# Moving the emptying of a shared PSUM bank behind two other copies on ScalarE

## The chip, the cores and the metric

The kernel runs on one core of one Trainium2 chip. The metric is device time in microseconds, from launch to the end. Five engines work side by side, each on an instruction list of its own and in that list's order: TensorE (PE in the profile; its weight loads are shown apart as PEld), VectorE (DVE), ScalarE (ACT), GpSimd (POOL) and SyncE (SP), which only issues DMAs. They meet through semaphores: an instruction can wait until a counter has reached a value, and can raise one when it is done.

## The reference, cut to what matters

The input is 16 sequences of 256 tokens with 256 features. A first block (norms, a gated fold, an FFN) makes x1. Then comes attention with 16 heads of 64 features, and after it a mixture of 8 experts. The change touches the attention alone, which is this:

```python
shift = jax.nn.silu(t) @ W_ada.T + b_ada
h = _ln(x, ln1_g, ln1_b) + shift
qkv = (h @ Wqkv.T).reshape(b, n, 3, H, HD)
q = _ln(qkv[:, :, 0].transpose(0, 2, 1, 3), qn_g, qn_b)
k = _ln(qkv[:, :, 1].transpose(0, 2, 1, 3), kn_g, kn_b)
v = qkv[:, :, 2].transpose(0, 2, 1, 3)
scores = jnp.einsum('bhnd,bhmd->bhnm', q, k) / jnp.sqrt(jnp.float32(HD))
attn = jax.nn.softmax(scores, axis=-1)
o = jnp.einsum('bhnm,bhmd->bhnd', attn, v)
o = o.transpose(0, 2, 1, 3).reshape(b, n, H * HD)
x = x + o @ Wout.T
gate = jax.nn.softmax(tok @ Wgate.T, axis=-1)
```

## The kernel before, in words

The program has three stages one after the other: `first_block`, `attention` and `experts`. In `attention` every engine runs a Python-unrolled `steps(step)`: t goes from -2 to 17, and step t works on the scores of sequence t while it prepares sequences t+1 and t+2 and finishes sequences t-1 and t-2. Each step has eight places, s = 0 to 7, one for each pair of heads. Nothing is scheduled automatically: the order of each engine's instructions is the order of the code, and the waits are written by hand.

Products that need more than fp32r's precision are done three times with operands that are split into a high and a low part (`qT_h` and `qT_l`, and so on). ScalarE makes the high part by a copy into fp32r, VectorE or GpSimd the low one by a subtraction.

**At place s TensorE does**, in this order (L1213 to L1236): `scores` of pair s (12 issues of two 256-column products, L1092); `transposes` of the probabilities of pair s-1 (L1104) into the banks `pT_bank`; `fill(t, 2s)`; two `chunk`s of the q, k, v projection where there are any (L147, 12 products of 512 columns, at s = 0, 1, 4, 5, 6, 7), or the output projection (at s = 2, 3); `fill(t, 2s+1)`; and `values` of pair s-1 (L1119), which multiplies the transposed probabilities with v.

**A fill** is a small job that goes through one PSUM bank, `tr` = banks[0]. TensorE transposes something into it, and ScalarE's `empty` copies it out with a scale and a bias. The table `TR_FILLS` gives each step 16 slots, two for each place: x2 in slot 1, h in slot 2, gates in slot 3, and the eight qk blocks (normed q and k of sequence t+1) in slots 5, 7, 8, 9, 10, 11, 12 and 13. As there is one bank, each fill waits in `tr_free` until the fill before it has been emptied: `fill(t, 11)`, say, waits for the `out_qk` that `empty` raised after slot 10. Slot 1 to 3 do the same with `out_x2`, `out_h` and `out_gates`. For t = 14 alone the last qk block moves from slot 13 to slot 14. A qk fill is L1185, emptied by L1271; h is L1181, emptied by L1265 in two instructions into `aT` (rowsT in the profile); gates is L1195, emptied by L1278.

**At place s ScalarE does**, in this order (L1307 to L1348): empty slot 2s-1; copy o_h out (L1317); the exponentials `exps` of pair s (L1247, four instructions, each with a short read of its sum), which wait for `shift`, the minimum that VectorE takes over the scores (L1474); empty slot 2s, if there is one; copy the even half of the transposed probabilities, `pT`, out of its bank (L1332), for which `values` of that pair waits; `high_parts` (L1304), high parts of qk blocks that have been emptied: one at s = 3 and 4, two at s = 5, 6 and 7; and the copies of the two chunks out of their banks (L1298 for v, L1291 with L1293 for q and k).

Even slots in use are thus 2 (h, s = 1), 8, 10 and 12 (qk, s = 4, 5, 6), and 14 at t = 14. At t = 14 and s = 7 the order was already another one, by the variable `late`: there the emptying of slot 14 stood behind seven of the high parts.

Of the kernel before, what the change touches and what calls it, by code (L numbers as in the profile page):

```python
# [40 lines left out]
def live(b):  # L41

    return not isinstance(b, int) or 0 <= b < NB


def wait(eng, sem, per, b, n):


    if n <= 0:
        b, n = b - 1, n + per  # L50
    if live(b):
        eng.wait_ge(sem, b * per + n)
# [815 lines left out]
PAIRS = H // 2  # L868
# [16 lines left out]
def pair_at(t, s, lag, odd):  # L885

    return (t, s - lag, odd) if s >= lag else (t - 1, s - lag + PAIRS, 1 - odd)
# [6 lines left out]
LAST_NEAR = NB - 2, 5  # L894
# [9 lines left out]
def taken_at(t, s, odd):  # L904

    if t == NB:
        return [(t - 1, q, 1 - odd) for q in {0: (PAIRS - 3, PAIRS - 2), 2: (PAIRS - 1,)}.get(s, ())]
    before = (t, s - 1) if s > 0 else (t - 1, PAIRS - 1)
    return [(b, q, odd if b == t else 1 - odd) for b, q, _ in values_at(*before, 0)]
# [9 lines left out]
def fill_at(t, i):  # L919

    if i < 0:
        t, i = t - 1, i + 2 * PAIRS
    for name, j, slot in TR_FILLS:
        if slot == LATE_FILL and t == LAST_NEAR[0]:
            slot += 1
        if slot == i:
            return t + TR_LAG[name], name, j
    return -1, None, 0


def attention(nc, exponent, weights, rows_of, banks, ident, x1_rows, hbias, cols, x2_rows, logit, out, a, halves, sbuf, sems):
# [4 lines left out]
    s = ExitStack()  # L936
    with s:
# [29 lines left out]
        def first(b):  # L967

            return isinstance(b, int) and b == 0
# [7 lines left out]
        def fill_bank(b):  # L977

            return score_bank[0] if b >= NB - 2 else tr

        def closing(b):

            return isinstance(b, int) and b == NB - 1

        def o_at(q, its):

            return q + 2 * its if q < 2 else q + 2
# [5 lines left out]
        def values_bank(b, q):  # L993

            return (chunk_bank[1] if late(b, q) and q % 2 == 0 else o_bank)[:, 0:T]
# [8 lines left out]
        def block_of(parts, j, its):  # L1004

            e = QK_ORDER[j]
            part = parts[e % QKC // 2]
            at = 4 + 4 * its if e % 2 else 0
            return part[:, at:at + 4, e // QKC * P:(e // QKC + 1) * P]

        def raw_block(j):

            return raw[:, QK_ORDER[j], :].rearrange("p (m n) -> p m n", m=4)
# [23 lines left out]
        with nc.Block() as block:  # L1037
# [202 lines left out]
            def _(act):  # L1240
# [10 lines left out]
                def seeds(b, n):  # L1251
                    wait(act, rooted, 2 * TT, b, 2 * n + 1)
                    nc.scalar.activation(logs[:, :], ssq[:, n, :], ACT.Ln).then_inc(seeded, 1)
                    wait(act, seeded, 2 * TT, b, 2 * n + 1)
                    wait(act, normed, 8, b - 1, (n + 1) * QKC)
                    nc.scalar.activation(rq[:, n, :], logs[:, :], ACT.Exp, scale=-0.5).then_inc(seeded, 1)

                def empty(b, name, j, its):
                    if name is None or not live(b) or name == "h" and first(b):
                        return  # L1260
                    if name == "h":
                        wait(act, tr_h, 1, b, 1)
                        wait(act, a_lo, 1, b - 1, 1)
                        for k in range(KT):
                            last = nc.scalar.activation(aT[:, k, :], tr[:, k * T:(k + 1) * T], ACT.Identity,  # L1265
                                                        bias=hbias[:, k, bass.ds(b, 1)], scale=cols[:, LN1_G + k:LN1_G + k + 1])
                        last.then_inc(out_h, 1)
                    if name == "qk":
                        wait(act, tr_qk, 8, b, j + 1)
                        g = QN_G if QK_ORDER[j] % QKC < 2 else KN_G  # L1270
                        nc.scalar.activation(raw_block(j), tr[:, :].rearrange("p (m n) -> p m n", m=4), ACT.Identity,  # L1271
                                             bias=cols[:, g + 1:g + 2], scale=cols[:, g:g + 1]).then_inc(out_qk, 1)
                    if name == "x2":
                        wait(act, tr_x2, 1, b, 1)
                        nc.scalar.activation(x2T[:, :, :].rearrange("p k n -> p (k n)"), fill_bank(b)[:, :], ACT.Copy).then_inc(out_x2, 1)
                    if name == "gates":
                        wait(act, tr_gates, 1, b, 1)
                        nc.scalar.activation(logit[:, bass.ds(b * TT, TT), :], fill_bank(b)[:, 0:TT * E].rearrange("p (n e) -> p n e", n=TT), ACT.Copy).then_inc(out_gates, 1)  # L1278

                def projected(b, n):  # L1280
                    wait(act, tr_proj, TT, b, n + 1)
                    wait(act, tr_gates, 1, b - 1, 1)
                    nc.scalar.activation(proj[:, n, :], proj_bank(b, n)[:, 0:D], ACT.Copy).then_inc(out_proj, 1)
# [16 lines left out]
                def high_parts(t, s, js, odd):  # L1300
                    for j in js:
                        if live(t + 1) and HIGH_PAIR[j] == s:
                            wait(act, out_qk, 8, t + 1, j + 1)
                            nc.scalar.activation(block_of((qT_h, kT_h), j, 1 - odd), raw_block(j), ACT.Copy).then_inc(qk_hi, 1)  # L1304

                def step(t, odd):
                    for s in range(PAIRS):  # L1307
                        if not closing(t) and not closing(t - 1):
                            if s - 1 in PROJ_PAIRS and live(t - 1):
                                projected(t - 1, PROJ_PAIRS.index(s - 1))  # L1310
                            empty(*fill_at(t, 2 * s - 1), 1 - odd)
                        for b, q, its in taken_at(t, s, odd):
                            if live(b):
                                wait(act, pv_done, PAIRS, b, q + 1)
                                if q in (0, 2):
                                    wait(act, tr_proj, TT, b - (2 if q == 0 else 1), TT)
                                nc.scalar.activation(o_h[:, o_at(q, its), :], values_bank(b, q), ACT.Copy).then_inc(o_hi, 1)  # L1317
                        if closing(t) or closing(t - 1):
                            empty(*fill_at(t, 2 * s - 1), 1 - odd)
                        for n in range(TT):  # L1320
                            if live(t + 1) and s == SEED_PAIR[n]:
                                seeds(t + 1, n)
                        late = t == LAST_NEAR[0] and s == PAIRS - 1
                        if live(t):
                            exps(t, s)
                        if not late:
                            empty(*fill_at(t, 2 * s), 1 - odd)
                        b, q, _ = pair_at(t, s, 1, odd)
                        if live(b):
                            wait(act, pT_done, H, b, 2 * q + 1)  # L1330
                            wait(act, pv_done, PAIRS, b, q - 1)
                            nc.scalar.activation(pT[q % 2 * 2][:, :, :].rearrange("p m n -> p (m n)"), pT_bank[0][:, :], ACT.Copy).then_inc(pT_act, 1)  # L1332
                        high_parts(t, s, range(7 if late else 8), odd)
                        if late:
                            empty(*fill_at(t, 2 * s), 1 - odd)
                            high_parts(t, s, (7,), odd)
                        for c, j in chunks_at(t, s):
                            if live(c):
                                chunk(c, j, odd)
                        if closing(t) and s in PROJ_PAIRS:  # L1340
                            projected(t - 1, PROJ_PAIRS.index(s))
                        for q in range(4):
                            if t == -1 and s == WOUT_HIGH_PAIR[q]:
                                nc.scalar.activation(flat(wo_h[:, :, :])[:, q * 512:(q + 1) * 512], flat(o_raw)[:, q * 512:(q + 1) * 512], ACT.Copy).then_inc(wo_hi, 1)
                        if live(t) and s == PIECE_PAIRS[0]:
                            wait(act, ew_piece, 32, t, 16)
                            wait(act, ew_stored, 32, t - 1, 32)
                            nc.scalar.activation(ew_h[:, :], ew_raw[:, :], ACT.Copy).then_inc(ew_piece, 8)  # L1348
                steps(step)

            @block.gpsimd
# [768 lines left out]
```

## Time and profile before

| | us |
|---|---|
| time, median of 3 runs | 1434.52 (1434.29 to 1436.28) |
| the profiled execution's own time | 1434.52 |
| its span | 1432.7 |
| PE busy, share of the span | 1374.8, 96% |
| ACT busy | 1038.2, 72% |
| DVE busy | 970.0, 68% |
| POOL busy | 911.8, 64% |

The time is the device's whole time, and the span is the part of it from the first to the last recorded instruction, so 1.8 us lie around the span. `first_block` ends and the attention begins, in overlap, near 340 us of the span; the attention ends near 1165 us, and one step of it is 51 us long. A busy share is an average over the three stages; the stretch of a stage is to be read by itself.

The table's PE figure counts products whose ends are modelled, so that neighbours overlap in it. The starts are what the rows below are read by.

### The profile page before, as it was taken

What the parts mean: (1) busy time and instruction counts of PE and PEld (TensorE: products, weight loads), DVE (VectorE), ACT (ScalarE), POOL (GpSimd) and SP (SyncE); (2) the same over time, 40 slices, a digit from 0 to 9 for tenths busy, and PEclk for the clock granted to TensorE, in tenths of its full rate; (3) what the DMA queues carried; (4) which work ended last, traced back from release to release, by engine and by line L of the source; (5) the groups of instructions that cost most, each with busy time, mean ns of one, the idle gap of its engine ahead of it and who ended that gap; (6) DMA issues with size and microseconds to landing.
All of it is one profiled execution on the core that took longest, in us unless ns stands there. A gap on an engine that the chain in (4) does not pass through costs nothing. (4 is left out here: it accounts for less than half of the span.)

```text
span 1432.7 us, 30456 instructions
## 1 busy us (share of the span) xinstructions
PE 1374.8 (96%) x10795; PEld 1180.7 (82%) x10795; DVE 970.0 (68%) x2250; ACT 1038.2 (72%) x2762; POOL 911.8 (64%) x855
## 2 busy tenths in 40 slices
PE   7799999997899999999999999999999988999996
PEld 6799999995678887887887788788878777889896
DVE  5876677654776676676667667766756568678763
ACT  5566666565898899889889888988988732476662
POOL 2576666652678768867877876786787620354643
PEclk9899999999999999999999999999999999999999
DMA  5342222111100100110110010011011046145522
GB/s 159 116 126 67 68 67 70 53 39 30 38 9 31 53 23 31 53 45 9 52 46 29 32 53 32 23 53 45 9 45 46 30 148 253 44 105 155 137 34 30
DMA packets 61638, 89.04 MB, mean 62 GB/s; under 512 B 6144, under 2 KB 50992, under 8 KB 58800
## 3 DMA queue, kind: packets, MB, share of 16 engines
q1 hardware_dynamic: 53232, 75.82, 16.3%
q0 software_dynamic: 6144, 8.39, 3.6%
q10 hardware_dynamic: 2112, 2.88, 0.6%
q8 instruction: 87, 1.43, 0.4%
q14 instruction: 63, 0.52, 0.1%
HBM read 61.90 MB, written 25.18 MB: 61 GB/s over the span
## 5 line engine op out<-in xcount | busy, mean ns | idle before, releaser
L1373 POOL TENSOR_TENSOR prob<-prob,share_p 128x512 f32<-128x512 f32 x256 | 271.3, 1066 | 192.9 <-DVE share_p L1480 191.4
L1474 DVE TENSOR_REDUCE shift<-bank 128x2 f32<-128x512 f32 x256 | 164.7, 685 | 213.1 <-PE bank L1092 213.1
L1247 ACT ACTIVATE prob<-bank,shift 128x256 f32<-128x256 f32 x512 | 236.9, 486 | 83.2 <-DVE shift L1474 83.1
L147 PE MATMUL bank<-wqkv_h,rowsT_h 128*128 128x512 f32 x384 | 158.7, 413 | 2.8 <-PEq L311 1.7
L147 PE MATMUL bank<-wqkv_h,rowsT_l 128*128 128x512 f32 x384 | 151.5, 394 | 0.0
L147 PE MATMUL bank<-wqkv_l,rowsT_h 128*128 128x512 f32 x384 | 151.0, 393 | 0.0
L1119 PE MATMUL bank<-pT,landing 128*64 128x256 f32 x1024 | 138.8, 392 | 3.7 <-ACT pT L1332 3.7
L1104 PE MATMUL bank<-ident,prob 128*128 128x128 f32 x1024 | 140.2, 280 | 1.2 <-POOL prob L1373 1.0
L1361 POOL TENSOR_TENSOR landing<-landing,rq 128x512 f32<-128x512 f32 x128 | 131.1, 1045 | 8.4 <-DVE rq L1428 8.4
L1104 PEld LDWEIGHTS bank<-ident,prob 128*128 128x128 f32 x1024 | 109.6, 141 | 19.4 <-issue 1.2
L1247 ACT ACTIVATION_READ_ACCUMULATOR prob<-bank,shift 128x1 f32 x512 | 111.1, 217 | 0.0
L1271 ACT ACTIVATE landing<-bank,cols 128x512 f32<-128x512 f32 x128 | 102.5, 801 | 4.4 <-PE bank L1185 2.9
L640 POOL TENSOR_TENSOR hid_l<-hid,hid_h 128x512 fp32r<-128x512 f32 x64 | 86.2, 1357 | 30.6 <-ACT hid_h L536 29.9
L532 ACT ACTIVATE hid<-bank,cols 128x256 f32<-128x256 f32 x128 | 53.3, 470 | 68.0 <-PE bank L147 68.0
L1119 PEld LDWEIGHTS bank<-pT,landing 128*64 128x64 f32 x1024 | 62.1, 136 | 45.0 <-issue 15.7
L1291 ACT ACTIVATE landing<-bank 128x512 f32<-128x512 f32 x128 | 83.7, 654 | 9.3 <-PE bank L147 9.2
L1092 PEld LDWEIGHTS bank<-kT_h,qT_h 64*128 64x128 f32 x512 | 48.0, 184 | 49.1 <-issue 45.0
L1505 DVE COPY pT<-bank 128x512 f32<-128x512 f32 x128 | 88.0, 687 | 0.5 <-issue 0.3
L1092 PE MATMUL bank<-kT_h,qT_h 64*128 64x256 f32 x512 | 85.6, 331 | 1.8 <-ACT prob L1247 1.3
L1470 DVE TENSOR_REDUCE ssq<-raw_sq 128x8 f32<-128x512 f32 x128 | 85.8, 672 | 1.3 <-ACT raw_sq L1293 0.8
L147 PEld LDWEIGHTS bank<-wqkv_h,rowsT_h 128*128 128x128 f32 x384 | 72.9, 190 | 16.4 <-issue 2.4
L147 PEld LDWEIGHTS bank<-wqkv_h,rowsT_l 128*128 128x128 f32 x384 | 72.5, 189 | 15.6
(324 smaller groups left out, 4579.4 us busy)
## 6 DMA issues: line engine op xcount, KB each, us to landing
landing<-in_fc1s SPq DMA_DIRECT2D x6, 1024.0 KB
landing<-in_fc2s SPq DMA_DIRECT2D x6, 1024.0 KB
rows<-in_x SPq DMA_DIRECT2D x16, 256.0 KB, 2.9
xT<-in_xT SPq DMA_DIRECT2D x16, 256.0 KB, 2.7
x_again<-in_x SPq DMA_DIRECT2D x16, 256.0 KB, 2.7
x_rows<-x SPq DMA_DIRECT2D x16, 256.0 KB, 3.1
rows<-x_rows SPq DMA_DIRECT2D x16, 256.0 KB, 3.1
x<-x_rows SPq DMA_DIRECT2D x16, 256.0 KB, 2.9
```

The source lines that it names most:

```text
L147: last = nc.tensor.matmul(out, a, b, start=(n == 0), stop=(n == 3 * len(ks) - 1))
L640: nc.gpsimd.tensor_tensor(hid_l[:, 2 * g:2 * g + 2, :], hid[:, 2 * g:2 * g + 2, :], hid_h[:, 2 * g:2 * g + 2, :].bitcast(F32), ALU.subtrac ...
L1092: mm = nc.tensor.matmul(score_bank[side][:, n * T:(n + 1) * T], q[r, at, n * P:(n + 1) * P], k[r, at, :], start=(i == 0), stop=(i == 2))
L1104: last = nc.tensor.transpose(pT_bank[side][:, m * T + n * P:m * T + (n + 1) * P], prob[q % 2 * 2 + side][:, n, m * P:(m + 1) * P], ident[: ...
L1119: last = nc.tensor.matmul(values_bank(b, q)[side * HD:(side + 1) * HD, :], v[its][:, m, h * HD:(h + 1) * HD], pT[q % 2 * 2 + side][:, m, : ...
L1247: last = nc.scalar.activation(prob[at][:, n, :], score_bank[side][:, n * T:(n + 1) * T], ACT.Exp, bias=shift[:, at, n:n + 1], scale=-1.0, ...
L1271: nc.scalar.activation(raw_block(j), tr[:, :].rearrange("p (m n) -> p m n", m=4), ACT.Identity, bias=cols[:, g + 1:g + 2], scale=cols[:, g ...
L1361: nc.gpsimd.tensor_tensor(part, part, rq[:, n, c * 8:(c + 1) * 8].unsqueeze(2).to_broadcast([P, 8, HD]), ALU.mult).then_inc(normed, 1)
L1373: nc.gpsimd.tensor_tensor(prob[at][:, :, :], prob[at][:, :, :], share[:, at, :].unsqueeze(2).to_broadcast([P, TT, T]), ALU.mult).then_inc( ...
L1470: nc.vector.tensor_reduce(ssq[:, n, c * 8:(c + 1) * 8], raw_sq[c % 2][:, :].rearrange("p (h d) -> p h d", h=8), AX, ALU.add).then_inc(summ ...
L1474: nc.vector.tensor_reduce(shift[:, s % 2 * 2 + side, :], score_bank[side][:, :].rearrange("p (n m) -> p n m", n=TT), AX, ALU.min).then_inc ...
L1505: nc.vector.tensor_copy(pT[q % 2 * 2 + 1][:, :, :].rearrange("p m n -> p (m n)"), pT_bank[1][:, :]).then_inc(pT_dve, 1)
```

## The change

On ScalarE the call `empty(*fill_at(t, 2 * s), 1 - odd)` is moved. It stood between the exponentials and the copy of pT, and now stands behind the copy of pT and the high parts, in all steps and places. At t = 14, s = 7 the order stays what it was. No instruction is added or removed, and the other four engines' code is the same.

```diff
-                        late = t == LAST_NEAR[0] and s == PAIRS - 1
                         if live(t):
                             exps(t, s)
-                        if not late:
-                            empty(*fill_at(t, 2 * s), 1 - odd)
                         b, q, _ = pair_at(t, s, 1, odd)
                         if live(b):
                             wait(act, pT_done, H, b, 2 * q + 1)
                             wait(act, pv_done, PAIRS, b, q - 1)
                             nc.scalar.activation(pT[q % 2 * 2][:, :, :].rearrange("p m n -> p (m n)"), pT_bank[0][:, :], ACT.Copy).then_inc(pT_act, 1)
+                        late = t == LAST_NEAR[0] and s == PAIRS - 1
                         high_parts(t, s, range(7 if late else 8), odd)
+                        empty(*fill_at(t, 2 * s), 1 - odd)
                         if late:
-                            empty(*fill_at(t, 2 * s), 1 - odd)
                             high_parts(t, s, (7,), odd)
                         for c, j in chunks_at(t, s):
                             if live(c):
```

ScalarE's list at place s = 5 of a step, before the change. The copy of slot 10 is the first L1271, that of slot 11 the second.

```order
L1247 ACTIVATE prob,denom<-bank,shift 128x256 x4
L1271 ACTIVATE landing<-bank,cols 128x512
L1332 ACTIVATE pT<-bank 128x512
L1304 ACTIVATE kT_h<-landing 128x4x128 x2
L1298 ACTIVATE landing<-bank 128x512 x2
L1271 ACTIVATE landing<-bank,cols 128x512
L1317 ACTIVATE o_h<-bank 128x256
```

The same place after the change, where L1332 has become L1329:

```order
L1247 ACTIVATE prob,denom<-bank,shift 128x256 x4
L1329 ACTIVATE pT<-bank 128x512
L1304 ACTIVATE kT_h<-landing 128x4x128 x2
L1271 ACTIVATE landing<-bank,cols 128x512
L1298 ACTIVATE landing<-bank 128x512 x2
L1271 ACTIVATE landing<-bank,cols 128x512
L1317 ACTIVATE o_h<-bank 128x256
```

The first L1271 has gone behind three instructions. At s = 6 it is the same with one qT_h and one kT_h, at s = 4 with one high part. At s = 1 the h fill has only pT to go behind. ScalarE's list there, before:

```order
L1247 ACTIVATE prob,denom<-bank,shift 128x256 x4
L1265 ACTIVATE rowsT<-bank,hbias,cols 128x256 x2
L1332 ACTIVATE pT<-bank 128x512
L1291 ACTIVATE landing<-bank 128x512
L1293 ACTIVATE raw_sq<-bank 128x512
```

and after, with the pair of L1265 moved by one place:

```order
L1247 ACTIVATE prob,denom<-bank,shift 128x256 x4
L1329 ACTIVATE pT<-bank 128x512
L1265 ACTIVATE rowsT<-bank,hbias,cols 128x256 x2
L1291 ACTIVATE landing<-bank 128x512
L1293 ACTIVATE raw_sq<-bank 128x512
```

TensorE's list, which is the same in both kernels, from an odd-slot fill on, with the semaphores that each instruction waits for. First stands the fill, then the values of a pair, then the scores of the next place and the first of its transposes:

```order
L1185 MATMUL bank<-ident,landing 128x128 [waits out_qk,normed]
L1185 MATMUL bank<-ident,landing 128x128 x3
L1119 MATMUL bank<-pT,landing 64x256 [waits o_lo,pT_dve,pT_act]
L1119 MATMUL bank<-pT,landing 64x256 x3
L1092 MATMUL bank<-kT_h,qT_h 128x256 [waits exped]
L1092 MATMUL bank<-kT_h,qT_h 128x256
L1092 MATMUL bank<-kT_l,qT_h 128x256 x2
L1092 MATMUL bank<-kT_h,qT_l 128x256 x2
L1092 MATMUL bank<-kT_h,qT_h 128x256 x2
L1092 MATMUL bank<-kT_l,qT_h 128x256 x2
L1092 MATMUL bank<-kT_h,qT_l 128x256 x2
L1104 MATMUL bank<-ident,prob 128x128 [waits shared,pT_dve,pT_act]
```

Nothing moved in it. `out_qk` is raised by L1271 for the fill before, and `pT_act` by the copy of pT.

## Rows read from the trace of the kernel before

**Rows 1.** Busy time in stretches; columns: from:to, length, engines, PEclk, DMA share, GB/s.
```profile
702.20:753.20 51.00, 51.00 (x393) 41.20 (x392) 35.26 (x81) 44.63 (x128) 38.79 (x37) 1.00 0.12 38
346.90:350.90 4.00, 4.00 (x12) 3.23 (x11) 2.07 (x4) 1.89 (x3) 2.44 (x3) 0.50 0.00 0
374.20:1165.00 790.80, 782.55 (x6065) 628.96 (x6064) 534.52 (x1221) 679.19 (x1952) 592.41 (x550) 1.00 0.11 36
```

**Rows 2.** Waits of PE over the span: total us, times, longest.
```profile
PE bank L1119 <- ACT pT L1332: 3.7, 3, 1.8
PE bank L1185 <- ACT landing L1271: 3.7, 3, 1.7
```

**Rows 3.** Timeline of ACT, s = 5: start, length, instruction, idle before.
```profile
700.78 0.79 ACT L1271 ACTIVATE landing<-bank,cols 128x512 f32<-128x512 f32 x1
701.44 0.61 ACT L1332 ACTIVATE pT<-bank 128x512 f32<-128x512 f32 x1
...
702.96 1.11 ACT L1298 ACTIVATE landing<-bank 128x512 f32<-128x512 f32 x2
...
705.53 0.47 ACT L1247 ACTIVATE prob<-bank,shift 128x256 f32<-128x256 f32 x1 [0.53 <-DVE shift L1474]
```

**Rows 4.** Timeline of PE, end of s = 5.
```profile
702.25 0.60 PE L1185 MATMUL bank<-ident,landing 128*128 128x128 f32 x4
702.78 1.08 PE L1119 MATMUL bank<-pT,landing 128*64 128x256 f32 x8
```

**Rows 5.** Timelines of ACT and PE, s = 6.
```profile
707.34 0.79 ACT L1271 ACTIVATE landing<-bank,cols 128x512 f32<-128x512 f32 x1
...
709.52 0.62 ACT L1291 ACTIVATE landing<-bank 128x512 f32<-128x512 f32 x1
...
708.82 0.60 PE L1185 MATMUL bank<-ident,landing 128*128 128x128 f32 x4
```

**Rows 6.** Timelines of ACT and PE, s = 4, and ACT's start of s = 5.
```profile
746.85 1.11 ACT L1298 ACTIVATE landing<-bank 128x512 f32<-128x512 f32 x2
...
749.95 0.47 ACT L1247 ACTIVATE prob<-bank,shift 128x256 f32<-128x256 f32 x1 [1.05 <-DVE shift L1474]
...
746.66 0.60 PE L1185 MATMUL bank<-ident,landing 128*128 128x128 f32 x4
```

**Rows 7.** Timelines of ACT and PE, s = 1.
```profile
725.76 1.03 ACT L1265 ACTIVATE rowsT<-bank,hbias,cols 128x256 f32<-128x256 f32 x2
726.66 0.62 ACT L1332 ACTIVATE pT<-bank 128x512 f32<-128x512 f32 x1
727.13 0.63 ACT L1291 ACTIVATE landing<-bank 128x512 f32<-128x512 f32 x1
...
727.23 0.95 PE L1195 MATMUL bank<-wgate,proj 128*128 128x8 f32 x8
```

**Rows 8.** Timelines of PE and ACT in step t = -1.
```profile
343.77 0.80 PE L1185 MATMUL bank<-ident,landing 128*128 128x128 f32 x4 [1.72 <-ACT landing L1271]
346.38 1.09 PE L1185 MATMUL bank<-ident,landing 128*128 128x128 f32 x4 [1.81 <-POOL landing L1361]
...
353.34 0.63 PE L1185 MATMUL bank<-ident,landing 128*128 128x128 f32 x4 [1.01 <-ACT landing L1271]
...
358.21 0.63 PE L1185 MATMUL bank<-ident,landing 128*128 128x128 f32 x4 [1.01 <-ACT landing L1271]
...
352.42 0.77 ACT L1271 ACTIVATE landing<-bank,cols 128x512 f32<-128x512 f32 x1
```

**Rows 9.** Timelines of PE and ACT in step t = 0: values that wait for pT.
```profile
374.53 1.08 PE L1119 MATMUL bank<-pT,landing 128*64 128x256 f32 x8 [0.21 <-ACT pT L1332]
384.98 1.08 PE L1119 MATMUL bank<-pT,landing 128*64 128x256 f32 x8 [1.77 <-ACT pT L1332]
...
384.32 0.61 ACT L1332 ACTIVATE pT<-bank 128x512 f32<-128x512 f32 x1
```

**Rows 10.** Timeline of PEld, end of s = 5.
```profile
702.01 0.59 PEld L1185 LDWEIGHTS bank<-ident,landing 128*128 128x128 f32 x4
```

## The prediction

> **What bounds the kernel now.** I read the busy time in stretches first. Over one step of the attention, 51.00 us long, PE is busy for all 51.00 at its full clock, while ACT has 44.63 of 51, DVE 35.26 and POOL 38.79 [rows 1]. Over the whole attention PE's busy time is 782.55 of 790.80 us [rows 1]. So this stage lasts as long as PE's list does. A copy on ACT costs nothing in itself, but what makes PE stand still for a moment is paid in full, as there is no idle time into which it could fall. The list of waits comes next: it shows how much of PE's time another engine's copies take now. The two kinds that the change touches sum to 3.7 us each, three times each [rows 2]. The reader should see from this how little there is to win: even if every wait of the values for pT went away, it would be 3.7 us. Last I read the timelines of ACT and PE side by side at the four places where an even slot is in use, since a move of a copy is read from who wants its bank next, and when.
>
> **The change, part by part.** Nothing is added or removed; ACT's sum of work before the chunk copies stays. Two things move: pT and the high parts come earlier, and the emptying of the bank comes later.
>
> What comes earlier. pT is done 0.66 us sooner at s = 4, 5, 6 (from 701.44 back to 700.78, [rows 3]) and 0.90 us sooner at s = 1 (726.66 to 725.76, [rows 7]). Its reader on PE, the values, stands behind the odd fill in PE's list. At s = 5 the values start at 702.78 right behind their fill, with no idle shown [rows 4], so nothing is won there. Of the three waits for pT one is at a place where the order changes: at 374.53, t = 0, s = 1, with 0.21 us [rows 9]. That one goes: -0.2 us. The one at 384.98 (s = 3, the other long one is its twin at s = 2) has no even fill ahead of it and stays. The high parts come earlier too, but their readers are subtractions on POOL and DVE that PE doesn't wait for at these places: 0.
>
> What comes later. At s = 5 the copy of slot 10 starts at 700.78, and its successor begins 0.66 us later (701.44). Behind pT and two high parts it would start 0.66 us ahead of the chunk copy, which stays at 702.96 because the same work stands ahead of it [rows 3]: 702.30, which is 1.52 us later than now. PE wants the bank for slot 11 at 702.25 [rows 4]. How long after the copy's start a waiting fill begins is shown in step t = -1, where it did wait: copy at 352.42, fill at 353.34, 0.92 us [rows 8]. So the fill would begin at 703.22, and PE stands still for 0.97 us. At s = 6: chunk copy 709.52, moved copy 708.86, fill 709.78 instead of 708.82 [rows 5]: 0.96 us. At s = 4 there is one high part only: 746.85, 746.19, 747.11 instead of 746.66 [rows 6]: 0.45 us. At s = 1 the next user is the gates fill at 727.23. The pair of h copies takes 0.90 us to the next start, so it would begin at 726.23, end 1.03 later at 727.26 [rows 7], and with the 0.15 us that lie between the end of a copy (352.42 + 0.77 = 353.19) and the fill that waited for it (353.34, [rows 8]) the gates begin at 727.41: 0.18 us.
>
> Do these stalls add up over places and steps? Behind the waiting fill in PE's list stand the values, then the scores of the next place. ACT's exponentials wait for these: at the start of s = 5 ACT was idle for 1.05 us before them [rows 6] and at s = 6 for 0.53 us [rows 3], released by VectorE's minimum over the scores. So the exponentials move with PE, all copies behind them too, and the next place meets the same conflict in full. PE's odd fill stands behind the chunks, so the chunks themselves are not late and their copies on ACT only gain room. Odd slots are emptied at the start of the next place, where nothing changes.
>
> How often: the trace repeats these rows in every step, within 0.02 us. s = 4 and s = 5 have the conflict for t = 0 to 14, 15 times; s = 6 for t = 0 to 13, 14 times, since at t = 14 the last fill is in slot 14 behind the next scores. For s = 1 there must be both h and gates, t = 2 to 13, 12 times. In step -1 there are no exponentials ahead of the empties, and ACT waits for PE there; it does the high parts in that wait, and I count 0. At the end of step 14 I expect a few tenths either way and count 0.
>
> Sum: 15 x 0.45 = 6.8; 15 x 0.97 = 14.5; 14 x 0.96 = 13.4; 12 x 0.18 = 2.2; less 0.2. That is 36.7 us. The profiled execution took 1434.52 us, which is also the median of the runs, so the forecast is 1471.2 us.
>
> Its bounds. What isn't seen is the length of the handover in the full stream. The shortest is that from pT to the values: 384.32 + 0.61 = 384.93 to 384.98, 0.05 us instead of 0.15 [rows 9]. 0.10 less at each of 56 places makes 5.6 us less: 1465.6. On the other side, the weight load of the fill now starts at 702.01, 0.24 us ahead of its first product at 702.25 [rows 10, 4], hidden under the chunk's last product. If that whole lead were laid open behind the wait at the 44 places of s = 4, 5 and 6, it would be 10.6 us more: 1481.8. I take the value between, since it comes from the same pair of instructions.
>
> PE's clock. In step -1 two idle times of 1.72 and 1.81 us, 2.6 us apart, were followed by a stretch of 4.0 us at half the clock (0.50, that is 1.2 instead of 2.4 GHz) [rows 8, 1]. Two of 1.01 us, at 353.34 and 358.21, were followed by none: the four transposes behind each took 0.63 us, against 1.09 us for those at 346.38 [rows 8]. The stalls that I expect have 0.97 us, 6.6 us apart, and resemble the latter. By the Trainium skill, TensorE: Matmul & The Clock Gate, section "A second HAM failure mode: psum-queue depth-cycling", a kernel that cycles through PSUM banks can leave PE idle for such short and frequent moments between groups of products that the clock gate swings between its two levels. By that rule the clock would fall here too, and the third rival below would hold; the two waits of 1.01 us speak against it.
>
> **The rivals.**
> - The stalls are partly absorbed. If ACT did not follow PE from place to place, the delay of s = 4 would already give the bank's copy at s = 5 room, and only the largest of the three would be paid in each step. That makes 15 x 0.97 + 12 x 0.18 = 16.7, less 0.2: 1451.0 us. For it speaks that ACT is busy for 44.63 of 51 us [rows 1] and so not far from being a bound itself. Against it stand the 1.05 and 0.53 us of idle time at exactly the two places that matter.
> - Not slower. The fill finds its bank empty in time, and what is left is the earlier pT. The one wait that goes is 0.21 us: 1434.3 us; with all waits of the values for pT gone it would be 3.7 us [rows 2], 1430.8 us. The point from which it decides is the slack of the fill: the copy ends at 701.57 [rows 3] and the fill starts at 702.25 [rows 4], 0.68 us, and a delay of up to that, less the handover of 0.15 us, is free. The delay is 1.52 us. So this needs a copy that starts 1 us sooner than the list allows.
> - The clock falls. If after the stalls of s = 5 and 6 each step has one stretch of some 4 us at half rate as in [rows 1], it costs half of that, 2 us, in 15 steps: 30 us on top, 1501 us.
>
> **How the numbers follow.** Forecast 0.83; partly absorbed 0.07; clock 0.05; not slower 0.05. The forecast's bounds are 1465.6 and 1481.8; with a little room below for places that don't repeat, the range is 1464 to 1481, and what lies outside are the rivals and the thin end of the forecast. A measurement of this kernel can tell 0.2%, 2.9 us, from no change. All cases but not slower are slower by more than that: 0.95. Not slower splits into same 0.03 and faster 0.02.
>
> **What would show it.** In the profile after, PE's waits should have a row L1185 <- ACT landing L1271 with about 47 entries (44 and the three of now, as far as these stay) and some 35 us in total with a longest near 1.7, and a row L1195 <- ACT rowsT with 12 entries and 2 us. ACT's copy of slot 10 should start 1.5 us after its exponentials end, not at once. The step should be 53.4 to 53.6 us long instead of 51, and PE's idle time in the attention should grow from 8 to about 45 us. The clock should stay at 1.00 in all of the attention. The wait of 0.21 at t = 0 should be gone. The forecast is wrong if PE shows no wait at these fills, if the stall at s = 5 is much below that at s = 6, or if products inside the steps take twice the time.

## The result and the profile after

The changed kernel takes 1472.39 us (median of 4 runs, 1471.24 to 1474.55), against 1434.4 us for the kernel before on the same chip. The ratio is 1.0264, with a 95% interval of 1.0246 to 1.0282: slower by 38 us. The forecast was 1471.2 us, in a range of 1464 to 1481. The profiled execution took 1470.9 us, of which 1469.1 are its span, 36.4 more than before.

The page's first section of the kernel after:

```profile
PE 1384.1 (94%) x10795; PEld 1174.2 (80%) x10795; DVE 961.7 (65%) x2250; ACT 1045.2 (71%) x2762; POOL 913.1 (62%) x855
```

The same instructions ran. The busy times of the five engines have each moved by less than 10 us (TensorE's from 1374.8 to 1384.1), and the span has grown by 36.4. In the view of busy time by stretches, the attention and one step of it (columns as in [rows 1]):

```profile
374.20:1200.00 825.80, 790.73 (x6046) 622.17 (x6044) 523.80 (x1214) 684.56 (x1948) 591.52 (x550) 1.00 0.11 34
702.20:755.97 53.77, 51.78 (x394) 40.88 (x394) 34.54 (x81) 45.07 (x129) 38.74 (x36) 1.00 0.11 35
```

One step is now 53.77 us long. TensorE is idle for 2.0 of them as the view shows it, where it had no idle time in [rows 1]. The clock stays at 1.00. TensorE's waits, where [rows 2] had 3.7 and 3.7 us:

```profile
PE bank L1185 <- ACT landing L1271: 32.3, 48, 1.7
...
PE bank L1119 <- ACT pT L1329: 3.5, 2, 1.8
```

So the wait of a fill for the bank that ScalarE has yet to empty went from 3 times to 48, and one of the three waits for pT is gone. Of the 48, 44 are at s = 4, 5 and 6, three were there before, and one is the fill at the end of t = 14. ScalarE at s = 5, in the kernel after (timeline; start, length, instruction), answers to [rows 3]:

```profile
716.45 0.61 ACT L1329 ACTIVATE pT<-bank 128x512 f32<-128x512 f32 x1
716.93 1.17 ACT L1304 ACTIVATE kT_h<-landing 128x512 fp32r<-128x512 f32 x2
717.97 0.80 ACT L1271 ACTIVATE landing<-bank,cols 128x512 f32<-128x512 f32 x1
718.63 1.11 ACT L1298 ACTIVATE landing<-bank 128x512 f32<-128x512 f32 x2
...
722.22 0.47 ACT L1247 ACTIVATE prob<-bank,shift 128x256 f32<-128x256 f32 x1 [1.23 <-DVE shift L1472]
...
743.46 0.61 ACT L1329 ACTIVATE pT<-bank 128x512 f32<-128x512 f32 x1
743.94 1.04 ACT L1265 ACTIVATE rowsT<-bank,hbias,cols 128x256 f32<-128x256 f32 x2
```

and TensorE's fills in slots 9, 11 and 13, the gates, and slot 9 of the next step, answer to [rows 4 to 7], with the weight loads (PEld) of one fill and of the gates:

```profile
711.33 0.63 PE L1185 MATMUL bank<-ident,landing 128*128 128x128 f32 x4 [0.32 <-ACT landing L1271]
...
718.91 0.63 PE L1185 MATMUL bank<-ident,landing 128*128 128x128 f32 x4 [0.79 <-ACT landing L1271]
718.88 0.42 PEld L1185 LDWEIGHTS bank<-ident,landing 128*128 128x128 f32 x4 [1.18 <-issue]
719.47 1.08 PE L1119 MATMUL bank<-pT,landing 128*64 128x256 f32 x8
...
726.49 0.63 PE L1185 MATMUL bank<-ident,landing 128*128 128x128 f32 x4 [0.84 <-ACT landing L1271]
...
745.13 1.03 PE L1195 MATMUL bank<-wgate,proj 128*128 128x8 f32 x8
745.10 0.97 PEld L1195 LDWEIGHTS bank<-wgate,proj 128*128 128x128 f32 x8 [0.44 <-issue]
...
765.10 0.63 PE L1185 MATMUL bank<-ident,landing 128*128 128x128 f32 x4 [0.32 <-ACT landing L1271]
```

The copy at 717.97 starts 1.52 us behind its old place, which was where pT's copy starts now (716.45), and the fill follows 0.94 us behind it, at 718.91. The reader should take the cost from starts, not from the idle times in brackets. From the fill of s = 4 to that of s = 5 it is now 7.58 us (711.33 to 718.91), and from there to s = 6 again 7.58. Before, s = 5 to 6 was 6.57 (702.25 to 708.82 in [rows 4, 5]). So a stall costs 1.01 us where its bracket says 0.79 or 0.84. From slot 13 to the gates it is 18.64 instead of 18.41, from the gates to slot 9 19.97 instead of 19.43 ([rows 5 to 7]), and no bracket stands at the gates at all. The brackets count from the modelled end of the product before, and its last part, 0.17 us or so, lies behind the next one's start when nothing waits.

Following the starts of TensorE's products through the whole attention gives the ledger. In it each stall has the same size in every step, within 0.02 us:

| place | per stall, us | times | us |
|---|---|---|---|
| s = 4 | 0.49 | 15 | 7.4 |
| s = 5 | 1.02 | 15 | 15.3 |
| s = 6 | 1.01 | 14 | 14.1 |
| gates, s = 1 | 0.27 | 12 | 3.2 |
| t = 0, s = 1, pT earlier | -0.28 | 1 | -0.3 |
| end of t = 14 and start of t = 15 | -0.4 | 1 | -0.4 |

The sum is 39.3 us. The rest of the difference of the spans lies outside: the after trace is 1.0 us ahead before the first moved place of t = 0 is reached, and its last stage is some 1.9 us shorter. The experiments below, e7 aside, show starts of the first scores between 0.8 us ahead of the kernel before's and 1.9 us behind it, in kernels whose first block is the same, so I take the first of these for a difference between executions. The second is not explained by anything shown here: the last stage's code is the same too.

### The profile page after: what moved, and what is told of

It is laid out like the page before. It is cut to its first block and busy times, and to the rows that moved or that the text cites. A ratio compares the mean times of both kernels' runs of the same rounds, so it can differ in the third digit from the quotient of the medians.

```text
span 1469.1 us, 30456 instructions
## 1 busy us (share of the span) xinstructions
PE 1384.1 (94%) x10795; PEld 1174.2 (80%) x10795; DVE 961.7 (65%) x2250; ACT 1045.2 (71%) x2762; POOL 913.1 (62%) x855
## 5 line engine op out<-in xcount | busy, mean ns | idle before, releaser
L1104 PE MATMUL bank<-ident,prob 128*128 128x128 f32 x1024 | 140.4, 280 | 0.5 <-POOL prob L1371 0.5
L1104 PEld LDWEIGHTS bank<-ident,prob 128*128 128x128 f32 x1024 | 109.6, 141 | 18.6 <-POOL prob L1371 1.0
L1185 PE MATMUL bank<-ident,landing 128*128 128x128 f32 x512 | 79.2, 278 | 34.5 <-ACT landing L1271 32.3
L1247 ACT ACTIVATION_READ_ACCUMULATOR prob<-bank,shift 128x1 f32 x512 | 105.2, 206 | 0.0
L1271 ACT ACTIVATE landing<-bank,cols 128x512 f32<-128x512 f32 x128 | 102.8, 803 | 2.1 <-PE bank L1185 0.6
L532 ACT ACTIVATE hid<-bank,cols 128x256 f32<-128x256 f32 x128 | 53.4, 471 | 68.2 <-PE bank L147 68.2
L1185 PEld LDWEIGHTS bank<-ident,landing 128*128 128x128 f32 x512 | 58.0, 142 | 53.8 <-issue 48.5
```

What stands on the lines that cost most here:

```text
L1104: last = nc.tensor.transpose(pT_bank[side][:, m * T + n * P:m * T + (n + 1) * P], prob[q % 2 * 2 + side][:, n, m * P:(m + 1) * P], ident[: ...
L1185: last = nc.tensor.transpose(tr[:, m * P:(m + 1) * P], raw_block(j)[:, m, :], ident[:, :])
L1247: last = nc.scalar.activation(prob[at][:, n, :], score_bank[side][:, n * T:(n + 1) * T], ACT.Exp, bias=shift[:, at, n:n + 1], scale=-1.0, ...
```

## The experiments

Each was timed against the kernel before on the same chip. The diffs of e1, e3, e5 and e8 are against the kernel before, those of e2, e4, e6 and e7 against the kernel after.

**e1: only the h copy moved.**

```diff
-                        if not late:
+                        if not late and not (s == 1):
                             empty(*fill_at(t, 2 * s), 1 - odd)
...
                         high_parts(t, s, range(7 if late else 8), odd)
+                        if not late and (s == 1):
+                            empty(*fill_at(t, 2 * s), 1 - odd)
```

> The kernel before, with only the h copy (s = 1) moved behind the copy of pT; the qk copies of s = 4, 5, 6 stay where they were. Bank theory (a late copy makes the next fill on TensorE wait, and every such wait is paid in full): 12 steps have gates behind h and lose what the profile after shows there, 0.20 + 0.07 us each, 3.2 us; less 0.3 us won at t = 0: 1437.3 us. Rival, the cost at the other places comes from the h copy too (through rowsT): a good part of the 38 us, over 1445 us. Rival, no effect, since TensorE shows no idle time before the gates fill in the kernel after: 1434.1 us.

Measured: 1437.41 us, ratio 1.0021 (1.0011 to 1.0030), 2.8 us more. The starts of the scores step up by 0.27 us in each of t = 2 to 13 and by nothing else, behind 0.28 us won at t = 0. There is no row L1195 <- ACT rowsT among the waits, and yet the 3 us are there. That is what the bank theory asks for, at a stall that the list of waits doesn't show.

**e2: behind pT, ahead of the high parts.**

```diff
                         late = t == LAST_NEAR[0] and s == PAIRS - 1
+                        if not late:
+                            empty(*fill_at(t, 2 * s), 1 - odd)
                         high_parts(t, s, range(7 if late else 8), odd)
-                        empty(*fill_at(t, 2 * s), 1 - odd)
+                        if late:
+                            empty(*fill_at(t, 2 * s), 1 - odd)
                         if late:
                             high_parts(t, s, (7,), odd)
```

> All even-slot copies stand behind pT but ahead of the high parts. Bank theory: the copy at s = 5 would start at 701.26 and free the bank at 702.18, just before TensorE wants it at 702.25; so no wait at s = 4, 5 and 6, and only the h places cost: 1437.3 us. Rival, every delay of the copy costs its own length (0.48 us at 44 places) whether or not there is slack: 1434.4 + 21 + 3 = 1458 us. The two differ by 21 us.

Measured: 1438.28 us, ratio 1.0024 (1.0013 to 1.0036). ScalarE and TensorE at s = 5 in its timelines:

```profile
704.41 0.80 ACT L1271 ACTIVATE landing<-bank,cols 128x512 f32<-128x512 f32 x1
...
706.12 1.11 ACT L1298 ACTIVATE landing<-bank 128x512 f32<-128x512 f32 x2
...
705.44 0.60 PE L1185 MATMUL bank<-ident,landing 128*128 128x128 f32 x4
```

The copy is 0.48 us late, as pT's copy now has its old place (703.93), and the fill has no wait: it was wanted 1.03 us behind the copy's start and needs 0.92 to 0.94. Up to there the delay is free, as forecast, and the rival (20 us more) is out. What was lost at s = 4, 5 and 6 came with the high parts; the 3 to 4 us that are left fit the gates' 12 stalls.

**e6: behind pT and one high part.**

```diff
-                        high_parts(t, s, range(7 if late else 8), odd)
-                        empty(*fill_at(t, 2 * s), 1 - odd)
+                        js = [j for j in range(7 if late else 8) if HIGH_PAIR[j] == s]
+                        high_parts(t, s, js[:1], odd)
+                        if not late:
+                            empty(*fill_at(t, 2 * s), 1 - odd)
+                        high_parts(t, s, js[1:], odd)
+                        if late:
+                            empty(*fill_at(t, 2 * s), 1 - odd)
```

> The even-slot copy behind pT and one high part only; the second high part of s = 5 and 6 stands behind it. Bank theory: all three places now lose what s = 4 lost, 0.49 us: 44 x 0.49 + 12 x 0.27 - 0.3 = 24.5 us, 1458.9 us. Between behind pT alone (no loss at these places) and behind two high parts (1.02 us), so the cost should begin at a threshold of slack and then grow by the 0.52 us of each copy. Rival, a fixed price for a fill that has to wait at all: as in the kernel after at s = 5 and 6, 1472 us.

Measured: 1458.01 us, ratio 1.0162 (1.0146 to 1.0177), 0.9 us from the expectation. Its waits:

```profile
PE bank L1185 <- ACT landing L1271: 16.9, 47, 1.7
```

All three places now step up by 0.49 or 0.50 us. With no, one and two high parts ahead of the copy a place loses 0, 0.49 and 1.02 us. That is a threshold, and behind it the loss grows as the delay does, by about the 0.52 us of one more copy; there is no fixed price for a wait.

**e3: only s = 5 moved** (as e1, with `s == 5`).

> Only the copy of s = 5 is moved behind pT and the high parts, 15 places. Bank theory with full addition: 15 x 1.02 us, 1449.7 us, with TensorE waits of 0.8 us before L1185 and none elsewhere in the steps. Rival, absorption (the stalls of s = 4, 5 and 6 share one delay, and the 38 us are not made of three parts): one place alone would cost nearly what a whole step lost, 2.5 us each, 1472 us, or, if the next places catch up, nearly nothing.

Measured: 1451.69 us, ratio 1.0122 (1.0107 to 1.0138), 17 us. In the starts each of the 15 steps has one rise of 1.01 us, at s = 5, and nothing over 0.05 us at its other places. That is the same size as in the kernel after, where s = 4 stalls ahead of it and s = 6 behind it. So the stalls add up, and absorption is out. Another 0.35 us are lost once, in t = 0, s = 3, which the edit doesn't touch. The timeline of PE there, and a stretch of it (columns as in [rows 1]):

```profile
379.09 1.08 PE L1119 MATMUL bank<-pT,landing 128*64 128x256 f32 x8 [1.77 <-ACT pT L1332]
...
381.37 1.97 PE L1104 MATMUL bank<-ident,prob 128*128 128x128 f32 x8
383.13 1.00 PE L1185 MATMUL bank<-ident,landing 128*128 128x128 f32 x4
384.66 1.08 PE L1119 MATMUL bank<-pT,landing 128*64 128x256 f32 x8 [0.54 <-ACT pT L1332]
...
380.50:383.90 3.40, 3.40 (x22) 3.06 (x20) 2.28 (x5) 2.17 (x10) 2.12 (x3) 0.50 0.00 0
```

The eight transposes took 1.97 us instead of 1.09 (as L1104 has elsewhere): the granted clock was 0.50 for these 3.4 us, which began 1.4 us behind the end of a wait of 1.77 us. The same two waits of 1.77 us are in the kernel before (one of them in [rows 9]), and there the clock stayed at 1.00. Why it fell in one execution and not in the other is open.

**e4: the kernel after, with TensorE's odd fill behind the values.**

```diff
-                            fill(t, 2 * s + 1)
+                            if s not in (4, 5, 6):
+                                fill(t, 2 * s + 1)
                         for b, q, its in values_at(t, s, odd):
                             if live(b):
                                 values(b, q, its)
+                        if not closing(t) and s in (4, 5, 6):
+                            fill(t, 2 * s + 1)
```

> The kernel after, with TensorE's list changed: at s = 4, 5, 6 the odd fill stands behind the values instead of ahead of them, 1.01 us later. ScalarE's order is that of the kernel after. Bank theory: the fill at s = 5 is then wanted at 703.26 and the bank is free at 703.22, so the waits at 44 places go, and the gates' 3 us stay: 1437.3 us. Rival, the loss comes from ScalarE's own order (late copies hold up the exponentials or the chunks), not from who stands behind the waiting fill: stays near 1472 us.

Measured: 1444.12 us, ratio 1.0066 (1.0051 to 1.0082). With ScalarE's order untouched, 28 of the 38 us go as soon as something that doesn't need the bank stands ahead of the fill. The loss is thus in what queues behind the waiting fill on TensorE, and not in ScalarE's own order. But 7 us more are left than I had expected; e5 looks for their cause.

**e5: the same list of TensorE with ScalarE's old order.** The edit is e4's, made in the kernel before.

> Control for e4: TensorE's list as in e4 (odd fill of s = 4, 5, 6 behind the values), ScalarE's order as in the kernel before. e4 lost about 9.5 us, where only the gates' 2.9 us had been expected; its steps are longer by 0.13, 0.20 and 0.13 us at s = 4, 5 and 6, without a wait shown. Theory A, the new order of TensorE's list costs this by itself (a fill right ahead of the scores, its loads and theirs no longer overlap as before): 15 x 0.46, 1441.4 us, and the same 0.13, 0.20, 0.13 here. Theory B, it is what is left of the late bank (the fill at s = 5 had only 0.04 us to spare): none of it here, 1434.5 us.

Measured: 1442.09 us, ratio 1.0047 (1.0032 to 1.0062), with the same rises as in e4, 0.14, 0.19 and 0.14 us at s = 4, 5 and 6. Theory A holds: that part is the price of e4's edit itself. With e1's 2.8 us for the gates these 6.9 us make up e4's 9.5, so nothing is left there of the stalls at s = 4, 5 and 6. The weight loads of TensorE at s = 5 in e5:

```profile
700.28 0.63 PEld L1119 LDWEIGHTS bank<-pT,landing 128*64 128x64 f32 x8 [0.35 <-ACT pT L1335]
701.30 0.42 PEld L1185 LDWEIGHTS bank<-ident,landing 128*128 128x128 f32 x4 [0.39 <-issue]
701.88 0.19 PEld L1092 LDWEIGHTS bank<-kT_h,qT_h 64*128 64x128 f32 x2 [0.17 <-issue]
```

TensorE's first products of these three groups start at 700.28, 701.30 and 701.88 too: each first load begins only as its product does, with an idle load path before it. In the kernel before the fill's load began 0.24 us ahead of its product, at 702.01 [rows 10, 4], under the chunk's last one. Behind the values no load of the fill is pulled ahead. The values' and the scores' first loads began with their products in the kernel before too (702.78 and 703.79), so the fill alone has lost a lead. That this lost lead is the 0.14 to 0.19 us is likely, but no run shows it.

**e7: behind the chunk copies as well.**

```diff
                         high_parts(t, s, range(7 if late else 8), odd)
-                        empty(*fill_at(t, 2 * s), 1 - odd)
+                        if late:
+                            empty(*fill_at(t, 2 * s), 1 - odd)
...
                         for c, j in chunks_at(t, s):
                             if live(c):
                                 chunk(c, j, odd)
+                        if not late:
+                            empty(*fill_at(t, 2 * s), 1 - odd)
```

> The even-slot copy of s = 1, 4, 5, 6 behind the chunk copies as well: 0.95 us more at s = 4 and 5 (two copies), 1.91 us more at s = 1 and 6 (four). Bank theory with full addition: 15 x 1.44 + 15 x 1.97 + 14 x 2.92 + 12 x 2.18 = 118 us, 1552.6 us, with TensorE's clock at 1.00 in the steps. Rival, the clock: stalls of 2 to 3 us let it fall to half as behind the 1.72 and 1.81 us of step -1, some 2 us in each step or at each place: 30 to 100 us more, 1583 us or over.

Measured: 1606.11 us, ratio 1.1187 (1.1170 to 1.1205), 53 us over the addition alone. TensorE's waits, the fill of s = 6 in its timeline, and three stretches (columns as in [rows 1]), of 3.4 us behind a fill of s = 5, of 5 us around and behind that of s = 6, and of the attention:

```profile
PE bank L1185 <- ACT landing L1271: 95.8, 52, 2.8
PE bank L1195 <- ACT rowsT L1265: 28.7, 12, 2.4
```

```profile
735.48 1.09 PE L1185 MATMUL bank<-ident,landing 128*128 128x128 f32 x4 [2.78 <-ACT landing L1271]
```

```profile
468.50:471.90 3.40, 3.40 (x21) 2.06 (x22) 0.00 (x0) 1.16 (x2) 2.71 (x3) 0.50 0.02 5
735.00:740.00 5.00, 4.52 (x25) 2.86 (x25) 0.00 (x0) 1.50 (x3) 0.14 (x1) 0.50 0.01 2
374.20:1340.00 965.80, 845.82 (x6113) 661.91 (x6114) 531.83 (x1231) 704.59 (x1977) 594.56 (x553) 0.95 0.09 30
```

Here both theories are right. The stalls add up, and in every step TensorE falls to half clock (0.50, 1.2 GHz) during or behind the stall at s = 6, whose bracket is 2.13 to 2.78 us. In some steps it falls behind shorter ones too: behind the 2.4 us of the gates, and at 468.5 behind a wait of 1.81 us at s = 5. In other steps the same waits of 1.81 and 2.4 us left it at 1.00.

The sum has to be made for one execution. The profiled one took 1612.09 us and was the slowest of the four, 59.5 us over the addition alone. Some 10 us of them were lost in step -1, where this edit delays copies too. Some 9 us are stalls larger than expected, 1.63 us at s = 4 and 2.66 at the gates instead of 1.44 and 2.18. The remaining 40 or so I put down to the clock: a mean of 0.95 over 965.8 us is 97 us at half rate, which could cost up to 48 us. The clock was my rival for the change itself. It is real, but in the kernel after it stayed at 1.00 behind stalls of 0.8 us.

**e8: a version meant to beat both.** The two long waits for pT, that of 1.77 us in [rows 9] and its twin, are at t = 0, s = 3 and 2, where no projection stands in TensorE's list yet. There, and only there, both halves of pT are copied sooner; for t < 2 the h copy stands behind pT, as no gates follow it. `copy_pT` holds ScalarE's waits and copy of pT as they were.

```diff
+                        early = t == 0 and s in (2, 3)
...
+                        if early:
+                            copy_pT()
                         if live(t):
                             exps(t, s)
-                        if not late:
+                        if not late and not (s == 1 and t < 2):
                             empty(*fill_at(t, 2 * s), 1 - odd)
...
+                        if not early:
+                            copy_pT()
                         high_parts(t, s, range(7 if late else 8), odd)
+                        if not late and (s == 1 and t < 2):
+                            empty(*fill_at(t, 2 * s), 1 - odd)
...
-                        if live(t):
+                        early = t == 0 and s in (2, 3)
+                        if live(t) and not early:
                             invert(t, s, 0)
...
                             nc.vector.tensor_copy(pT[q % 2 * 2 + 1][:, :, :].rearrange("p m n -> p (m n)"), pT_bank[1][:, :]).then_inc(pT_dve, 1)
+                        if live(t) and early:
+                            invert(t, s, 0)
```

> A version that should beat both: the kernel before, with three edits in the first steps alone. At t < 2 the h copy stands behind pT (no gates follow it there), and at t = 0, s = 2 and 3, where no projection covers TensorE, ScalarE copies pT ahead of the exponentials and VectorE copies its half ahead of the reciprocal. Theory: values of these two places start when VectorE's copy is done, some 0.95 us sooner each, and 0.28 us at s = 1: 2.2 us faster, 1432.3 us, the two waits of 1.77 us down to about 0.8. Rival, the exponentials become late by the copy ahead of them, so that the next scores wait instead and nothing is won: 1434.2 us.

Measured: 1432.21 us over 11 runs against 1435.24 of the kernel before on the same chip, ratio 0.9984 (0.9975 to 0.9993). PE in its timeline:

```profile
378.23 1.08 PE L1119 MATMUL bank<-pT,landing 128*64 128x256 f32 x8 [0.89 <-DVE pT L1516]
382.58 1.08 PE L1119 MATMUL bank<-pT,landing 128*64 128x256 f32 x8 [0.90 <-DVE pT L1516]
385.58 0.66 PE L1104 MATMUL bank<-ident,prob 128*128 128x128 f32 x4 [0.42 <-POOL prob L1383]
```

Both waits are down from 1.77 to 0.9 us, which won 0.88 us each, and 0.28 more at s = 1. Of this 0.66 us were given back at s = 4, where the transposes now wait for GpSimd's division, since VectorE's reciprocal for it comes behind other work. The trace thus accounts for 1.4 us of gain, and the ratio's interval reaches down to 1.0 us (0.07%). It is clear of no change, by little. Most of the 2.2 us that were expected were won and a third of them given back, so the expectation's agreement with the median is in part luck.

## Why the prediction was right, point by point

*The bound.* TensorE's list sets the stage, and what makes it stand still is paid in full. From the first scores of t = 0 to the fill that starts at 1148.71 us the starts of the kernel after fall back by 39.7 us against those of the kernel before, as the stalls add up to; e3 shows it for one place alone.

*What comes earlier wins 0.2 us.* 0.28 us, at t = 0 alone.

*What comes later.* The working started from the copy's new place and the handover of 0.92 us of [rows 8]. The copies came where they were put (1.52 us late) and the handover was 0.94 us. Each of the three terms was a little small, 0.45, 0.97 and 0.96 against 0.49, 1.02 and 1.01 us. 0.02 of it is the handover, and 0.03 lies behind the stalled fill, whose values follow 0.56 us behind its start (718.91 to 719.47) instead of 0.53 [rows 4].

*The gates' term was mis-sized:* 0.18 against 0.27 us. Of this 0.20 us is the wait and 0.07 us the eight small products behind it: from gates to values it was 0.89 us before and is 0.96 now. Their first load no longer starts ahead, which is the likely reason. The load of the gates began at 727.00 in the trace before and its product at 727.23; in the kernel after the two are 0.03 us apart (745.10 and 745.13).

*Do they add up.* Yes, for the reason given: the exponentials follow the scores. ScalarE's idle time ahead of them at s = 6 is 1.23 us in the kernel after (at 722.22), where it was 0.53 [rows 3], so they still start when the minimum over the scores is there. e3 excludes that the three places of a step share one delay.

*The end of t = 14* was counted 0. Its last place and the first ones of t = 15 gave back 0.4 us, as waits for other things became shorter there.

*The sum* of 36.7 us was 2.6 us under the ledger of 39.3, and close to the measured 38 because 1 to 3 us between executions lie in the other stages. The agreement to 1.2 us is therefore in part luck, and better than the working deserves.

*The marks in the profile.* Three were missed. I asked for some 35 us of waits at L1185, and there were 32.3; for a row of 12 waits at the gates, and there is none; and for an idle time of 45 us in the attention, where 825.80 less 790.73, 35 us, is shown. All three for one reason: I expected a stall to appear at its full length, while the views leave out some 0.2 us of each. The step of 53.4 to 53.6 us came out at 53.77, by the terms above.

*The clock.* It stayed at 1.00, and the prediction was right in that. One reading behind it was too loose: it says that the half clock of step -1 followed two waits, of 1.72 and 1.81 us. In the kernel before the clock was at half from 344.1 to 350.9 us, so it fell just behind the end of the first wait (343.77 in [rows 8]) and before the second began:

```profile
344.20:346.20 2.00, 0.37 (x2) 0.00 (x0) 1.18 (x4) 2.00 (x4) 1.42 (x2) 0.50 0.00 0
```

The rule from the Trainium skill, TensorE: Matmul & The Clock Gate, section "A second HAM failure mode: psum-queue depth-cycling", that short and frequent idle moments between groups of products can make the gate swing, did not show for 44 stalls of 0.3 to 0.8 us in the brackets; e7 shows such swings, at stalls of 1.81 to 2.78 us. The Trainium skill, TensorE: Matmul & The Clock Gate, section "Part 2: What happens when you issue a matmul", says that TensorE pulls weight loads ahead of products in flight. The trace agrees where nothing waits, with the lead of 0.24 us at [rows 10]; where the fill has to wait for its bank the lead is 0.03 us (718.88 and 718.91).

*Not slower* needed 1 us of slack that the list hadn't. e2 shows where that rival would have been right: a delay of 0.48 us is free at s = 4, 5 and 6.

## What to carry to other kernels

A copy that frees a bank should be placed by who wants the bank next and when, not by how busy the engine is that makes it. Subtract on the saturated engine's timeline: the reader's start, less the copy's start, less the handover, is the slack; what goes beyond it is paid at each place, in full, when the copying engine follows the reader around the loop. Read such costs from the distance between equal instructions in the two traces, since short stalls are shown too small or not at all. And look for waits in the first steps of a loop: there the cover that the order was tuned for is missing, and another order can be taken for those steps alone.

## What the runs showed of the hardware that I had not expected

- A stall of TensorE costs about 0.2 us more than the idle time shown before it, 1.01 against 0.79 to 0.84 us and 0.49 against 0.32, and the gates' wait of 0.20 us is not shown at all.
- Exchanging a fill and the values of a pair in TensorE's list, with no wait anywhere, costs 0.14 to 0.19 us a place, 7 us in all (e5).
- The same wait of 1.77 us left the clock alone in one execution and halved it for some 3 us in another (e3, 0.35 us lost). In e7 it fell at each stall of s = 6, of 2.13 to 2.78 us, and behind waits of 1.81 and 2.4 us in some steps but not in others.
- Executions of kernels with the same first block reach the attention up to 2.9 us apart.
